# Expert-choice operands padded to 128 rows, and a transposition moved ahead of the output product, in a one-of-eight expert layer

## What was changed

The output bias b2, the transposed choices (float32 and bfloat16) and the spreading matrix get 128 partitions instead of 8. VectorE sets the four buffers to zero at the stage's start, ahead of everything else it does there; the data then go into rows 0 to 7. The load of b2 goes to the end of the queue and waits for its zeros. The products that read these buffers now contract over 128 rows. In TensorE's unit the transposition of x of block n + 2 moves from behind the output product to ahead of it.

```diff
--- before.py
+++ after.py
@@ -1226,21 +1226,21 @@
         own = sb("own", [P, NHALF, NE])
         foldsum = sb("foldsum", [P, NHALF])
         folded = sb("folded", [P, NHALF, NE])
-        w2, b2 = sb("w2", [P, NHALF, D]), sb("b2", [NE, D])
-        spread32, spread = sb("spread32", [NE, NHALF, P]), sb("spread", [NE, NHALF, P], BF16)
+        w2, b2 = sb("w2", [P, NHALF, D]), sb("b2", [P, D])
+        spread32, spread = sb("spread32", [NE, NHALF, P]), sb("spread", [P, NHALF, P], BF16)
         order = sb("order", [P, BT, NE])
         xh, xt = sb("xh", [P, BT, D]), sb("xt", [P, 2, BTOK])
         hid, masked = (sb(n, [P, 2, NHALF, BTOK]) for n in ("hid", "masked"))
         peak, cand, picked = sb("peak", [P, BT]), sb("cand", [P, BT, NE]), sb("picked", [P, BT, NE])
-        pick32, pick16 = sb("pick32", [NE, 2, BTOK]), sb("pick16", [NE, 2, BTOK], BF16)
+        pick32, pick16 = sb("pick32", [P, 2, BTOK]), sb("pick16", [P, 2, BTOK], BF16)
         fresh, summed, added, add, measure, close = updater(c, ctx, tag, BT)
         ps_xt, ps_h, ps_small, ps_pick, ps_mask, ps_y = (
             c["psum"][:, 0], c["psum"][:, 1:3], c["psum"][:, 3], c["psum"][:, 4], c["psum"][:, 5:7], c["psum"][:, 7])
         ps_logit = ps_small[:, 0:BT * NE].rearrange("p (t e) -> p t e", e=NE)
         ps_fold = ps_small[:, 64:64 + NHALF * NE].rearrange("p (t e) -> p t e", e=NE)
 
-        weights, rstd_done, centred, fold_ps, ready, w_chain, dve_chain = (
-            sem(n) for n in ("weights", "rstd_done", "centred", "fold_ps", "ready", "w_chain", "dve_chain"))
+        weights, zeroed, rstd_done, centred, fold_ps, ready, w_chain, dve_chain = (
+            sem(n) for n in ("weights", "zeroed", "rstd_done", "centred", "fold_ps", "ready", "w_chain", "dve_chain"))
         xh_done, xt_ps, xt_sb, h_ps, logit_ps, h_sb, picked_done, pick_ps, pick_sb, mask_ps, masked_done, y_ps = (
             sem(n) for n in ("xh_done", "xt_ps", "xt_sb", "h_ps", "logit_ps", "h_sb", "picked_done", "pick_ps", "pick_sb",
                              "mask_ps", "masked_done", "y_ps"))
@@ -1251,8 +1251,10 @@
         @block.sync
         def _(sp):
             for dst, src in ((w1, "w1"), (b1, "b1"), (lns, "lns"), (lnb, "lnb"), (wg, "wg"), (own, "own"), (w2, "w2"),
-                             (b2, "b2"), (spread32, "spread"), (order, "order")):
+                             (spread32, "spread"), (order, "order")):
                 sp.dma_start(dst[tuple(slice(None) for _ in dst.shape)], w[src]).then_inc(weights, 16)
+            sp.wait_ge(zeroed, 1)
+            sp.dma_start(b2[0:NE, :], w["b2"]).then_inc(weights, 16)
 
         @block.tensor
         def _(pe):
@@ -1314,9 +1316,9 @@
             def unit(n, u):
                 products(n + 1, 1 - u)
                 spread_picks(n, u)
+                transpose_x(n + 2)
                 if later(n):
                     back(n - 1, 1 - u)
-                transpose_x(n + 2)
                 pick(n + 1)
 
             transpose_x(0)
@@ -1358,8 +1360,8 @@
                 act.wait_ge(pick_ps, n + 1)
                 if later(n, 2):
                     act.wait_ge(y_ps, n - 1)
-                nc.scalar.activation(pick16[:, u, :], ps_pick[0:NE, :], ACT.Copy)
-                nc.scalar.activation(pick32[:, u, :], ps_pick[0:NE, :], ACT.Copy).then_inc(pick_sb, 1)
+                nc.scalar.activation(pick16[0:NE, u, :], ps_pick[0:NE, :], ACT.Copy)
+                nc.scalar.activation(pick32[0:NE, u, :], ps_pick[0:NE, :], ACT.Copy).then_inc(pick_sb, 1)
 
             act.wait_ge(ready, 1)
             copy_xt(0, 0)
@@ -1368,13 +1370,18 @@
 
         @block.vector
         def _(dve):
+            nc.vector.memset(b2[:, :], 0.0).then_inc(zeroed, 1)
+            nc.vector.memset(pick32[:, :, :], 0.0).then_inc(zeroed, 1)
+            nc.vector.memset(pick16[:, :, :], 0.0).then_inc(zeroed, 1)
+            nc.vector.memset(spread[:, :, :], 0.0).then_inc(zeroed, 1)
             take_rstd(dve)
             dve.sem_inc(rstd_done, 1)
             w_step, w_settle, _ = chain(dve, w_chain, 0)
             dve.wait_ge(weights, n_weights)
             w_step(nc.vector.tensor_tensor(w1s[:, :, :], w1[:, :, :], lns[:, :].rearrange("p (e o) -> p e o", o=1)
                                             .broadcast_to([P, NE, EH]), ALU.mult))
-            w_step(nc.vector.tensor_copy(spread[:, :, :], spread32[:, :, :]))
+            dve.wait_ge(zeroed, 4)
+            w_step(nc.vector.tensor_copy(spread[0:NE, :, :], spread32[:, :, :]))
             dve.wait_ge(fold_ps, 1)
             w_step(nc.vector.tensor_tensor(folded[:, :, :], ps_fold, own[:, :, :], ALU.mult))
             w_settle()
```

## The computation

```python
def _L0_ffn_ref(x, Wg, ln_scale, ln_bias, W1, b1, W2, b2):   # E, H = 8, 32
    xt = x.reshape(Bs * Ts, Ds)
    logits = xt @ Wg.T
    top1 = jnp.argmax(logits, axis=-1)
    xhat = (xt - mu) * jax.lax.rsqrt(var + LN_EPS)
    def body(y, p):
        s_e, b_e, w1, bb1, w2, bb2, eid = p
        h = jax.nn.gelu((xhat * s_e + b_e) @ w1 + bb1, approximate=False)
        out = h @ w2 + bb2
        mask = (top1 == eid)[:, None].astype(out.dtype)
        return (y + mask * out, None)
...
x = x + _L0_attn_a_ref(_layernorm(x, axis=-1), ...)
x = x + _L0_ffn_ref(_layernorm(x, axis=-1), ...)
x = x + _L0_attn_b_ref(_layernorm(x, axis=-1), ...)
x = x + _L0_ffn_ref(_layernorm(x, axis=-1), ...)
...
```

## Where the time went without the edit

| | |
|---|---|
| median of 3 runs | 4381.15 us (4375.41 to 4385.93) |
| profiled execution: its own time, its span | 4377.7 us, 4375.9 us |
| TensorE matmul busy (PE) | 3960.5 us, 91% |
| TensorE weight loads busy (PEld) | 2736.7 us, 63% |
| VectorE busy (DVE) | 2984.5 us, 68% |
| ScalarE busy (ACT) | 2553.0 us, 58% |
| GpSimd busy (POOL) | 1284.7 us, 29% |
| mean granted TensorE clock | 0.977 of full speed |

### Profiler output for the unedited kernel

How to read it: one execution, slowest core, us unless ns; L and a number is a source line. 1 busy time by engine, 2 the same in 40 slices (tenths; PEclk the granted TensorE clock), 3 DMA queues, 4 the chain that set the end, 5 groups by cost and what they waited for, 6 DMA issues and landing times. The chain is left out here.

```text
span 4375.9 us, 121868 instructions
## 1 busy us (share of the span) xinstructions
PE 3960.5 (91%) x40048; PEld 2736.7 (63%) x40048; DVE 2984.5 (68%) x10726; ACT 2553.0 (58%) x6591; POOL 1284.7 (29%) x1697
## 2 busy tenths in 40 slices
PE   4999997989988899999999997879999999999887
PEld 3666665667755566666666664436777777777543
DVE  6999996568865555555555556976566656566699
ACT  4999995322222566666666663226666666666422
POOL 2222222233322433233333332103333333333211
PEclk9999998999999899999999998999999999999999
DMA  5444342000000211111111110000000000000000
GB/s 105 41 38 40 37 41 27 0 8 0 0 3 6 30 22 23 21 23 24 24 24 24 24 24 16 0 20 1 1 1 1 0 1 0 1 1 1 14 17 17
DMA packets 137177, 76.40 MB, mean 17 GB/s; under 512 B 10896, under 2 KB 135216, under 8 KB 136368
## 3 DMA queue, kind: packets, MB, share of 16 engines
q1 hardware_dynamic: 136880, 72.44, 13.4%
HBM read 14.74 MB, written 4.19 MB: 4 GB/s over the span
## 5 line engine op out<-in xcount | busy, mean ns | idle before, releaser
L2131 PE MATMUL banks<-r_kt,r_spread 128*32 128x256 f32 x8224 | 618.4, 391 | 55.4 <-ACT r_prob L1930 26.9
L1930 ACT ACTIVATE r_prob<-banks,r_nmax 128x256 f32<-128x256 f32 x1026 | 463.1, 521 | 327.6 <-DVE r_nmax L2013 319.1
L681 POOL TENSOR_SCALAR c_prob<-c_prob,c_share 128x128 f32<-128x128 f32 (+1 forms) x1024 | 427.3, 428 | 753.9 <-DVE c_share L798 753.9
L2013 DVE TENSOR_REDUCE r_nmax<-banks 128x2 f32<-128x512 f32 x513 | 353.4, 689 | 348.7 <-PE banks L2137 334.8
L724 ACT ACTIVATE c_prob<-c_sc,c_nmax 128x128 f32<-128x128 f32 (+1 forms) x1028 | 457.7, 447 | 42.5 <-DVE c_nmax L788 41.0
L379 ACT ACTIVATE a_prob<-a_sc,a_nmax 128x256 f32<-128x256 f32 x1026 | 452.0, 507 | 44.4 <-DVE a_nmax L451 41.1
L451 DVE CUSTOM_DVE_ANT_0 a_sc<-banks,a_bias 128x256 f32<-128x256 f32 x1028 | 388.1, 418 | 67.0 <-PE banks L551 54.8
L788 DVE CUSTOM_DVE_ANT_0 c_sc<-banks,c_mask 128x128 f32<-128x128 f32 (+1 forms) x1028 | 323.8, 353 | 126.3 <-PE banks L883 67.5
L2020 DVE COPY r_pt<-banks 128x512 f32<-128x512 f32 x256 | 275.8, 1077 | 124.2 <-PE banks L2147 124.2
L561 PE MATMUL banks<-ident,a_prob 128*128 128x128 f32 x2048 | 314.1, 276 | 28.3 <-ACT a_pt L388 18.0
L2147 PE MATMUL banks<-ident,r_prob 128*128 128x128 f32 x2048 | 336.6, 287 | 0.0
(11 more groups left out here) (283 smaller groups left out, 8403.1 us busy)
## 6 DMA issues: line engine op xcount, KB each, us to landing
a_stack<-a_parts SPq DMA_DIRECT2D x408, 64.0 KB
r_stack<-r_parts SPq DMA_DIRECT2D x408, 64.0 KB
x_stream<-in_x SPq DMA_DIRECT2D x8, 512.0 KB, 7.2
a_bias<-in_a_bias SPq DMA_DIRECT2D x4, 1024.0 KB, 8.6
out<-x_stream SPq DMA_DIRECT2D x16, 256.0 KB, 2.3
g_w<-in_g_w SPq DMA_DIRECT2D x2, 512.0 KB
f_w<-in_f_w SPq DMA_DIRECT2D x4, 128.0 KB
g_w_in<-in_g_in SPq DMA_DIRECT2D x2, 256.0 KB
```

Of the source, the lines that this page charges most:

```text
L681: ins = nc.gpsimd.tensor_scalar(prob[:, at, span], prob[:, at, span], 0.0, share[:, at, t:t + 1], ALU.add, ALU.mult)
L1930: ins = nc.scalar.activation(prob[:, s % 2, i, :], ps_s[:, s % 2, i * SEQ:(i + 1) * SEQ], ACT.Exp, bias=nmax[:, s % 2, i:i + 1], scale=-1.0)
L2013: nc.vector.tensor_reduce(nmax[:, s % 2, :], ps_s[:, s % 2].rearrange("p (i k) -> p i k", i=2), AX.X, ALU.min).then_inc(m_done, 1)
L2131: nc.tensor.matmul(ps_s[row:row + width, s % 2, i * SEQ:(i + 1) * SEQ], spread[:, u, q0 + j].rearrange("p h t -> p (h t)"), kt[:, u, :], s ...
```

## Forecast, written ahead of the run

TensorE was taken to bound the expert stages. Per stage, savings of 33.9, 0.4 and 1.5 us less 1.0 for memsets gave net 34.8, 70 us in two stages: 4311 us, range 4297 to 4338.

## Timing with the edit

The edit saved 1.6% of the run time.

| | before | after |
|---|---|---|
| median | 4379.05 us (4 runs, 4375.41 to 4385.93) | 4310.18 us (4 runs, 4308.07 to 4311.01) |
| profiled execution's span | 4375.9 us | 4308.2 us |
| mean granted TensorE clock | 0.977 | 0.977 |

The ratio is 0.9843, 95% interval 0.9829 to 0.9856: the changed kernel is faster by about 69 us.

The account below looks back on a forecast made before the run.

Parts of the forecast that it names:

- TensorE limits the expert stages, before and after: Expert stages: TensorE is the bound and stays so, as 2.26 us saved per block is below VectorE's slack of 2.97.
- each change between products of 128 and of 8 contracted rows cost TensorE 0.19 us: TensorE's expert blocks: one change of row count costs 0.19 us; padding removes ten per block, 1.9 us.
- The same price for all ten changes: Per block, eight changes in the output product and two around the spreading, all priced at 0.19 us each.
- The earlier transposition removes TensorE's idle 0.33 us per block: TensorE's unit: moving the transposition hides ScalarE's copy of transposed x behind the output product, saving 0.33 us per block.
- The memsets cost 1.0 us per stage: Stage start: four memsets estimated at 2 us, about half hidden behind ScalarE's table load, leaving 1.0 us of cost.
- The rival that the denser stream of matmuls would be granted the lower clock: TensorE at half clock: remaining 6.7 us per block becomes about 12, program near 4480 us; chance of slower 0.03.
- The 15 steady blocks: Each expert stage: 15 blocks saving 2.26 us each, 33.9 us.
- The first unit: Start of each expert stage: a saving of 0.4 us.
- the last output product: End of each expert stage: a saving of 1.5 us.

## Review

### Why the prediction was right

The prediction said 4311 us (4297 to 4338) from the profile of before; the time was 4310.18 us. The mechanism holds; that the total is met within 1 us is partly luck, as the sum at the end of this section shows. Point by point:

**TensorE limits the expert stages, before and after.** Right. Before, VectorE waited 95.3 us in all for the output product, after 32.6 us, as the groups of instructions by line show (the last entry is the idle time before the add and what ended it; first before, then after):

```profile
L222 DVE TENSOR_TENSOR f_fresh<-x_stream,banks 128x512 f32<-128x512 f32 x32 | 22.0, 688 | 95.3 <-PE banks L1311 95.3
```

```profile
L222 DVE TENSOR_TENSOR f_fresh<-x_stream,banks 128x512 f32<-128x512 f32 x32 | 22.0, 688 | 32.6 <-PE banks L1313 32.6
```

Per block that is 2.98 us, then 1.02 us: VectorE kept some slack, so what TensorE saved came through. The last block of each stage is the exception: there TensorE waits 0.56 us for VectorE's add after the change.

**The main cause: each change between products of 128 and of 8 contracted rows cost TensorE 0.19 us, and the padding removed ten of them per block.** Right, and shown by runs. With the padding alone the program took 4328.0 us instead of 4378.1, and the output product of a block 2.68 us instead of 4.22: 1.54 us for eight changes, 0.19 each. That it is the change and not the small product was shown without padding, by putting the bias products of two tiles side by side: the same products with four changes fewer per block took 4353.6 us, 24.5 us less, and four 8-row matmuls in a row took 0.64 us, not twice the 0.41 us of two.

What happens at a change is seen in TensorE's weight loads, in the timeline around the spreading product (PEld). Before, and then after with the matmul that follows:

```profile
860.57 0.19 PEld L1283 LDWEIGHTS banks<-f_xt,f_w1s 128*128 128x128 f32 x1 [0.24 <-issue]
861.52 0.11 PEld L1300 LDWEIGHTS banks<-f_pick,f_spread 8*128 8x128 bf16 x2 [0.76 <-issue]
```

```profile
824.12 0.19 PEld L1285 LDWEIGHTS banks<-f_xt,f_w1s 128*128 128x128 f32 x1 [0.24 <-issue]
824.55 0.10 PEld L1302 LDWEIGHTS banks<-f_pick,f_spread 128*128 128x128 bf16 x1 [0.24 <-issue]
824.98 0.59 PE L1302 MATMUL banks<-f_pick,f_spread 128*128 128x512 bf16 x2
```

With equal row counts the next weights are loaded 0.43 us ahead of their matmul (824.55 against 824.98), beneath the running one. Before, the first load of 8 rows came only at 861.52, right at the start of its own matmul, with a gap of 0.76 us behind the load in front. The load is no longer hidden when the row count changes. The Trainium skill, "TensorEngine Tiling (Array Packing)", Key Properties, says that changing the tiling mode drains TensorE; the time lost at the changes agrees, though the trace doesn't show which mode an 8-row product runs in. The Trainium skill, "TensorE: Matmul & The Clock Gate", Step-by-step, says that weight loads are pulled ahead of running matmuls, under conditions on where they go in the array, and that their time doesn't go by the row count: the trace agrees with both, the first by the 0.43 us, the second by the mean weight load in the output product before, 190 ns for 128 rows and 182 ns for 8. That a change of row count holds the load back is read from these rows, where the two go together; no run shows what inside TensorE does it.

**The same price for all ten changes.** Mis-sized. The prediction took 0.19 us also for the two changes around the bfloat16 spreading product. The timeline of TensorE's matmuls there, before and then after:

```profile
877.72 1.96 PE L1283 MATMUL banks<-f_xt,f_w1s 128*128 128x512 f32 x4
879.62 0.60 PE L1300 MATMUL banks<-f_pick,f_spread 8*128 8x512 bf16 x2
```

```profile
836.37 1.96 PE L1285 MATMUL banks<-f_xt,f_w1s 128*128 128x512 f32 x4
838.17 0.59 PE L1302 MATMUL banks<-f_pick,f_spread 128*128 128x512 bf16 x2
```

The products ahead of it took 879.62 - 877.72 = 1.90 us from start to start before and 1.80 after, the spreading product itself 0.53 and 0.43 (the next matmul started at 880.15 and at 838.60). By these starts the two changes cost about 0.1 us each. So 1.74 us, not 1.93, are accounted for per block; the padding alone shortened a block by 1.82 us, since the transpositions behind the output product ran 0.06 us shorter as well. Whether the lower price goes with the bfloat16 type, with the 512 columns, or with where around a change the time is counted, no run separates.

**The earlier transposition removes TensorE's idle 0.33 us per block.** Right in its mechanism, mis-sized by half: 0.33 us was the smaller of two values that alternate from block to block (the other is 0.44 to 0.48), and the idle time on the row is counted from the modelled end of the previous matmul, which includes its pipeline, and not from where the next one could have started. With the padding in place a block went from 7.23 us without the reordering to 6.60 with it, 0.63 us. Read by starts, the transposed choices took 0.93 to 1.04 us until the next products, and 0.43 us once the copy was hidden; the first of those products then ran 0.1 us shorter. The reordering alone took the program from 4378.1 to 4358.2 us. The two errors have opposite signs, 0.19 us too much for the changes and 0.30 too little here: 2.26 us per block were predicted, 2.45 measured.

**The memsets cost 1.0 us per stage.** Nearly right: 0.8 us in the first expert stage and 1.5 us in the second, from the start of VectorE's (or ScalarE's) work there to TensorE's first transposition (9.27 to 10.08 us, and 8.20 to 9.68 us). In the second stage no table load hid them. The four memsets themselves took 1.7 us, where 2 had been estimated.

**The clock.** The rival that the denser stream of matmuls would be granted the lower clock didn't come true: in the steady blocks of both expert stages the granted clock was 0.99 and 1.00 before and 1.00 in both after, with TensorE busy 90.0 of 90 us and 93.9 of 94 us after. The 0.99 is a single fall in the profile of before: from 814 to 816 us the granted clock was 0.50, the level of 1.2 GHz, though TensorE had been busy 59.7 of the 62.5 us up to 812.5 us. That block took 10.60 us, 1.6 us longer than its neighbours, so 1.6 us of the gain counted below come from that fall, which the steady blocks of the other profiles do not have.

**The sum.** 69.6 us had been summed for the two stages; that the time fits it so well is partly luck. Between the start of the first expert stage and GpSimd's first long product of the fifth stage the program took 695.5 us before, 641.0 with the padding alone, 674.7 with the reordering alone, 623.2 with both: 54.5 and 20.9 us alone, 72.3 together, so the parts nearly add up. The 15 steady blocks gave 37.5 us in the first stage (136.1 before, 98.6 after; 1.6 of it is the fallen clock) and 35.8 in the second (134.4 before, 98.6 after), where 33.9 had been put down for each. The first unit gave nothing instead of 0.4 us (4.72 us before and after in the first stage, as its wait for ScalarE's copy grew by 0.25 us), and the last output product, from the last transposition of the choices to VectorE's last add, gave 0.8 us instead of 1.5 (4.88 before, 4.11 after). The 4.9 us that came back behind the stages stood nowhere in the sum, and offset what the blocks gave beyond it.

The cause of that return is open. The seventh stage, from its first load's issue to the first load's issue of the last stage, took 1172.5 and 1172.7 us in the two profiles with padding and 1167.5, 1167.1 and 1168.7 us in the three without, though none of its instructions changed; no run shows why.

### What to carry to other kernels

On TensorE a product with few contracted rows between full ones costs more by the two changes of row count than by itself: here 0.4 us around two matmuls that take 0.22. Zero-padding its operands to 128 rows once, at the stage's start, removed that at no cost per product (4328.0 us for the program with the padding alone, against 4378.1); grouping the small products side by side removed a part of it without padding (4353.6 us). Only 8 and 128 rows were measured here. Look for it by starts, not by idle time: the lost time stood inside the busy share, and TensorE was busy nearly throughout before and after (119.6 of 125 us in the second expert stage before).

### What the runs showed of the hardware beside it

Columns did not behave like rows: the transposition of the choices has 128 rows and a stationary operand of 8 columns, stands between products of 128 columns, and shows no extra time (four matmuls in 0.43 us, 0.11 each).

A small VectorE operation on SBUF alone was seen to last as long as a GpSimd operation that started ahead of it. The timeline after, in two neighbouring blocks:

```profile
819.41 0.19 DVE L1212 TENSOR_TENSOR f_picked<-f_cand,f_peak 128x32 f32<-128x32 f32 x1
...
819.69 1.04 POOL L204 TENSOR_TENSOR f_xh<-x_stream,moments 128x512 f32 x1 [4.34 <-PE banks L1273]
```

```profile
826.29 1.04 POOL L204 TENSOR_TENSOR f_xh<-x_stream,moments 128x512 f32 x1 [4.35 <-PE banks L1273]
...
826.31 1.07 DVE L1212 TENSOR_TENSOR f_picked<-f_cand,f_peak 128x32 f32<-128x32 f32 x1
```

The same comparison of 32 elements per partition takes 0.19 us ahead of the GpSimd operation and 1.07 us when it starts 0.02 us behind it; both then end within 0.05 us of each other. In the profiles of the kernel before and of the three experiments none of the 34 comparisons took more than 0.20 us. These 0.88 us are most of the difference between the two values of VectorE's wait for the output product, 1.45 and 0.28 us, which alternate from block to block. The Trainium skill, "GPSIMD Engine Reference", Specifications, says that GpSimd shares its SBUF interfaces with VectorE and contends, among others, with VectorE instructions that have two SBUF inputs; these rows agree.
